# A new plan of steps for stage 1: chunk buffers, merged weight products, norms of the next tile and weight rounding

**Trace summary.** One profiled execution on the slowest core, in us unless ns is written; L12 is line 12 of the kernel. 1 busy time (PEld: TensorE's weight loads), 2 busy tenths in 40 slices (PEclk: granted clock), 3 DMA queues, 4 the chain that ended last, 5 costly groups with the idle time before them and its releaser, 6 DMA issues.

```text
span 1287.2 us, 15246 instructions; the slowest of 8 cores (1270.1 to 1287.2 us)
## 1 busy us (share of the span) xinstructions
PE 1072.7 (83%) x4592; PEld 443.3 (34%) x4592; DVE 874.5 (68%) x1256; ACT 591.3 (46%) x890; POOL 178.5 (14%) x133
## 2 busy tenths in 40 slices
PE   3756997267877898899999999999999989968875
PEld 0212332012323333344434444444444434423322
DVE  5587758686738777839785429796339792398974
ACT  3533646265774275445345433346433345233442
POOL 0090004512274332210000000000000000000000
PEclk8877998578978898899999999999999999988998
DMA  8996695677724765886897544451554443014411
GB/s 149 236 206 175 170 229 179 177 240 235 245 82 158 243 199 170 274 185 213 203 222 228 197 173 189 142 183 68 194 201 168 154 166 129 35 58 142 161 66 65
DMA packets 45711, 222.30 MB, mean 173 GB/s; under 512 B 4544, under 2 KB 6720, under 8 KB 32576
## 3 DMA queue, kind: packets, MB, share of 16 engines
q1 hardware_dynamic: 38800, 193.02, 45.2%
q0 software_dynamic: 6832, 28.31, 11.9%
HBM read 202.44 MB, written 38.80 MB: 187 GB/s over the span
## 4 chain that ended last, share of the span: by engine, by line
PE 51%; DVE 17%; DMA 14%; issue 10%; ACT 5%; POOL 2%; DVEq 0%; SPq 0%; ACTq 0%; POOLq 0%
PE PS L479 14%; PE PS L495 13%; PE PS L578 4%; DMA MB<-WQ 4%; PE PS L406 3%; PE PS L430 3%; DMA QB<-WQ 3%; PE PS L411 3%; PE PS L523 3%; PE PS L551 3%; DVE ALF L954 2%; DMA LW<-KVR 2%; DMA X<-XT 2%; PE PS L392 2%; ACT SQQ L1175 2%
## 5 line engine op out<-in xcount | busy, mean ns | idle before, releaser
L479 PE MATMUL PS<-XF,FP 128*128 128x512 bf16 x1024 | 236.6, 389 | 13.7 <-DVE X L881 6.1
L495 PE MATMUL PS<-HM,FP 128*128 128x512 bf16 x1024 | 232.7, 384 | 0.6 <-DVE X L881 0.5
L479 PEld LDWEIGHTS PS<-XF,FP 128*128 128x128 bf16 x1024 | 100.0, 100 | 144.3 <-issue 34.8
L495 PEld LDWEIGHTS PS<-HM,FP 128*128 128x128 bf16 x1024 | 100.5, 99 | 125.5 <-issue 9.9
L865 DVE SCALAR_TENSOR_TENSOR FP<-QB,PS 128x512 bf16<-128x512 f32 x128 | 81.5, 681 | 74.9 <-POOL QB L1452 36.2
L1257 ACT ACTIVATE HM<-PS,SM,QS 128x512 bf16<-128x512 f32 x128 | 96.0, 776 | 71.3 <-PE PS L479 70.9
L388 PE MATMUL PS<-SQC,ONES 128*128 128x512 bf16 x120 | 53.3, 444 | 73.6 <-ACT SQQ L1175 63.1
L881 DVE SCALAR_TENSOR_TENSOR X<-PS,QS,X 128x512 f32<-128x512 f32 x64 | 47.4, 746 | 92.2 <-PE PS L495 92.2
L833 DVE TENSOR_REDUCE MX<-MB 128x1 f32<-128x1024 f32 x64 | 75.1, 1208 | 48.9 <-DMA MB<-WQ 48.8
L1452 POOL TENSOR_SCALAR QB<-QB,QS 128x1024 f32<-128x1024 f32 x64 | 73.8, 1155 | 191.4 <-DMA QB<-WQ 190.6
L1156 ACT ACT_TABLE_LOAD x70 | 89.8, 1283 | 4.3 <-DMA SM<-SMI 3.1
(11 more groups left out here) (130 smaller groups left out, 1596.4 us busy)
## 6 DMA issues: line engine op xcount, KB each, us to landing
FP<-QD SPq DMA_DIRECT2D x48, 1024.0 KB, 5.9
MB<-WQ SPq DMA_DIRECT2D x64, 512.0 KB, 7.8
QB<-WQ SPq DMA_DIRECT2D x64, 512.0 KB, 6.2
LW<-KVRD SPq DMA_DIRECT2D x24, 768.0 KB, 4.7
QD<-FP SPq DMA_DIRECT2D x16, 1024.0 KB, 6.4
X<-XT SPq DMA_DIRECT2D x8, 1024.0 KB, 11.0
LW<-WCD SPq DMA_DIRECT2D x8, 1024.0 KB, 4.8
YT<-X POOLq DMA_DIRECT2D x8, 1024.0 KB, 4.1
```

Of the source, the lines that this page charges most:

```text
L479: ins = te.matmul(b, w[:, kk, fs], XF[:, kk, :], start=(kk == 0), stop=(kk == KT - 1))
L495: ins = te.matmul(b, w[:, kk, os_], HM[:, kk, :], start=(kk == 0), stop=(kk == 15))
```

**Old kernel.**

| | before |
|---|---|
| device time, median of 3 runs | 1290.4 us (1287.29 to 1291.11) |
| profiled execution, its own time | 1288.24 us |
| span of the trace, slowest core | 1287.2 us |
| spans of the 8 cores | 1270.1 to 1287.2 us |
| TensorE busy | 1072.7 us (83%) |
| VectorE busy | 874.5 us (68%) |
| ScalarE busy | 591.3 us (46%) |
| GpSimd busy | 178.5 us (14%) |

**Task.**

```python
def _L0_attn_ref(x, Wz, bz, Wh, bh, gamma, beta):      # gated linear recurrence
    k = jnp.einsum('btd,dh->bth', x, Wz) + bz
    log_tilde_h = _log_g(jnp.einsum('btd,dh->bth', x, Wh) + bh)
    ...
    h = jnp.exp(log_h)                                 # scan over the tokens
    out = (h - mean) * jax.lax.rsqrt(var + LN_EPS) * gamma + beta
    return out + x

def fake_quant_weight(w, bits=8):                      # L0 ffn: W_fc, W_proj
    qmax = 2.0 ** (bits - 1) - 1
    scale = jnp.max(jnp.abs(w)) / qmax                 # one scale for the whole tensor
    return jnp.clip(jnp.round(w / scale), -qmax - 1, qmax) * scale

def qat_lora_linear(x, W, b, A, B):
    return x @ fake_quant_weight(W).T + b + 2.0 * ((x @ A.T) @ B.T)
# L0 ffn: qat_lora_linear(gelu(qat_lora_linear(x, W_fc, ...)), W_proj, ...)

# L1 attn: k, v, r products of the token-shifted x, the wkv scan, product with Wo

def _L1_ffn_ref(x, weight, aux_weight1, aux_weight2, bias):
    h = jnp.einsum('btc,cd->btd', x, weight)
    h = jnp.einsum('btc,cd->btd', h, aux_weight1)
    h = jnp.einsum('btc,cd->btd', h, aux_weight2)
    return jnp.tanh(h + bias)

x = x + _L0_attn_ref(_layernorm(x), ...)
x = x + _L0_ffn_ref(_layernorm(x), ...)
x = x + _L1_attn_ref(_layernorm(x), ...)
x = x + _L1_ffn_ref(_layernorm(x), ...)
```

**Modification.**

- The chunks of the magnitude pass have six buffers for the first 24 chunks, then four. The two new buffers lie in the memory of tile 2's x. Six chunks are requested ahead of tile 1's x instead of four behind it.
- W1 of the merged products is loaded whole with A1 and A2 in tile 0; its second half lies in the memory of tile 2's x, where before it waited for the 16th product. Tile 2's x is loaded at step 2 of tile 1, behind the last merged product and chunk 23, instead of at step 12 of tile 0.
- 25 of the 32 merged products stand in tile 0 (before 18), and the last at step 1 of tile 1 (before step 6).
- The first norm of the next tile moves: tile 1's statistics from steps 1 and 2 to steps 3 and 4 of tile 0, and so on.
- The rounding units begin at step 5 of tile 1 instead of step 8, with 12 units in tile 1 (before 8); tile 0's feed-forward groups begin at step 9 of tile 1 (before step 12), and two products of its second part move from behind the last units to ahead of them.
- On GpSimd the units of a step are rounded ahead of the norm's pieces of that step.

```diff
--- before.py
+++ after.py
@@ -28,20 +28,21 @@
 NO = (0,) * STEPS
 HALF = (slice(0, 4), slice(4, 8))
 
-LN1_AT = {0: {1: range(0, 4), 2: range(4, 8)}, 1: {3: range(0, 4), 4: range(4, 8)}, 2: {5: range(0, 4), 6: range(4, 8)}}
-
-ROW1_AT = {0: 3, 1: 5, 2: 7}
-NORM1_AT = {0: {4: (0,), 5: (1,), 6: (2,), 7: (3,)}, 1: {6: (0,), 7: (1,), 8: (2,), 9: (3,)}, 2: {8: (0, 1), 9: (2,), 10: (3,)}}
+LN1_AT = {0: {3: range(0, 4), 4: range(4, 8)}, 1: {4: range(0, 4), 5: range(4, 8)}, 2: {5: range(0, 4), 6: range(4, 8)}}
+
+ROW1_AT = {0: 5, 1: 6, 2: 7}
+NORM1_AT = {0: {6: (0,), 7: (1,), 8: (2,), 9: (3,)}, 1: {7: (0,), 8: (1,), 9: (2,), 10: (3,)},
+            2: {7: (0,), 8: (1,), 9: (2,), 10: (3,)}}
 HS_LATE = {6: range(0, 4), 7: range(4, 7)}
 HS_SOON = {3: range(0, 2), 4: range(2, 4), 5: range(4, 5), 6: range(5, 6), 7: range(6, 7)}
-HS_AT = {0: HS_SOON, 1: HS_LATE, 2: {7: range(0, 7)}, 3: HS_SOON}
-
-COMP = {0: (0, 0, 0, 0, 0, 0, 0, 2, 3, 3, 3, 3, 2, 2), 1: (2, 2, 2, 2, 2, 2, 2, 0, 0, 0, 0, 0, 0, 0)}
-FILL = {0: (0, 1, 1, 2, 2, 2, 2, 2, 3, 2, 2, 2, 2, 1), 1: (3, 3, 3, 2, 2, 2, 3, 2, 3, 2, 2, 3, 2, 2),
+HS_AT = {0: HS_LATE, 1: HS_LATE, 2: {7: range(0, 7)}, 3: HS_SOON}
+
+COMP = {0: (0, 0, 0, 0, 0, 0, 0, 2, 3, 4, 4, 4, 4, 4), 1: (3, 4, 0, 0, 0, 0, 0, 0, 0, 0, 0, 0, 0, 0)}
+FILL = {0: (0, 1, 1, 2, 2, 2, 2, 2, 2, 2, 2, 2, 2, 2), 1: (3, 3, 3, 3, 2, 2, 2, 2, 3, 2, 2, 3, 2, 2),
         2: (2, 2, 2, 0, 0, 0, 0, 0, 0, 0, 0, 0, 0, 0)}
-QUANT = {1: (0, 0, 0, 0, 0, 0, 0, 0, 1, 1, 1, 1, 2, 2), 2: (1, 1, 1, 2, 2, 2, 2, 2, 2, 2, 2, 2, 2, 2),
-         3: (2, 2, 2, 2, 2, 2, 2, 2, 3, 2, 3, 2, 3, 2)}
-FFCAP = {1: (0,) * 12 + (2, 2), 2: (1,) * 8 + (3,) * 6, 3: (1, 2) * 4 + (3,) * 6}
+QUANT = {1: (0, 0, 0, 0, 0, 1, 1, 1, 1, 1, 1, 2, 2, 2), 2: (1, 1, 1, 1, 0, 2, 2, 2, 2, 2, 2, 2, 2, 2),
+         3: (2, 2, 2, 2, 2, 2, 2, 2, 2, 2, 2, 2, 2, 2)}
+FFCAP = {1: (0,) * 9 + (1, 1, 1, 2, 2), 2: (1, 1, 1, 1, 1, 1, 1, 1, 2, 2, 2, 3, 3, 3), 3: (1, 2) * 4 + (3,) * 6}
 POST_Q, POST_F = 2, 3
 FC_IN_L = (("fc", 24), ("fc", 25))
 
@@ -83,6 +84,13 @@
 
     w, r = divmod(c, 32)
     return (r // 16) * 8 + 4 * w + (r % 16) // 4, r % 4
+
+
+MAX_SIX = 24
+
+
+def max_buf(c):
+    return c % 6 if c < MAX_SIX else (c - MAX_SIX) % 4
 
 
 def quant_buf(n):
@@ -188,13 +196,13 @@
 
     X = [at("X%d" % t, t * 16 * KB, [P, KT, N], F32) for t in range(NT)]
 
-    MB = [at("MB%d" % i, (48 + 4 * i) * KB, [P, D], F32) for i in range(4)]
+    MB = [at("MB%d" % i, (48 + 4 * i if i < 4 else 24 + 4 * i) * KB, [P, D], F32) for i in range(6)]
     WZb = at("WZB", oW, [P, 2, KT, N], BF16)
     WHb = at("WHB", oW + 16 * KB, [P, 2, KT, N], BF16)
     H = at("H", oH, [P, KT, N], F32)
     XB = [at("XB%d" % i, oXB + 8 * KB * i, [P, KT, N], BF16) for i in range(2)]
     A1b = at("A1B", oQS, [P, KT, D], BF16)
-    W1b = [at("W1B%d" % i, o, [P, KT, N], BF16) for i, o in enumerate((oLO, oFP))]
+    W1b = [at("W1B%d" % i, o, [P, KT, N], BF16) for i, o in enumerate((oLO, 32 * KB))]
     A2b = at("A2B", oFP + 8 * KB, [P, KT, D], BF16)
     WCe = at("WCE", oFP + 8 * KB, [P, KT, D], BF16)
     PPb = at("PPB", oHM, [P, KT, D], BF16)
@@ -260,7 +268,7 @@
     W1D = [ev("w1_in%d" % h, 16) for h in range(2)]
     LORD, WCO = ev("lor_in", 16), ev("wc_out", 16)
     L1S = [ev("l1_w_out%d" % i, 16) for i in range(10)]
-    MBD = [ev("max_in%d" % i, 16) for i in range(4)]
+    MBD = [ev("max_in%d" % i, 16) for i in range(6)]
     QBD = [ev("quant_in%d" % i, 16) for i in range(4)]
     QDO = [ev("quant_out%d" % i, 16) for i in range(3)]
     XNO = [ev("x2n_out%d" % i, 16) for i in range(2)]
@@ -652,7 +660,7 @@
             stream[NT - 1, step] = []
             for n in units:
                 lora(n)
-                if n > 57:
+                if n > 59:
                     pr(0, 1, n - 58)
         turn[0] = (NT, 0)
         stream[NT, 0] = []
@@ -825,12 +833,12 @@
                 ve.tensor_mul(out[:, hs, :], H[:, hs, :], bc(bq, 4)).then_inc(XH.mark(t, i), 1)
 
         def reduce(c):
-            vw.wait_ge(*MBD[c % 4].at(c))
+            vw.wait_ge(*MBD[max_buf(c)].at(c))
             vw.wait_ge(*CONST.at())
             col = c % 32
             if c == 32:
                 vw.wait_ge(*MXALL.at("fc"))
-            ve.tensor_reduce(MX[:, col:col + 1], MB[c % 4][:], AX.X, OP.max, apply_absolute_value=True).then_inc(RED.mark(c), 1)
+            ve.tensor_reduce(MX[:, col:col + 1], MB[max_buf(c)][:], AX.X, OP.max, apply_absolute_value=True).then_inc(RED.mark(c), 1)
             if col == 31:
                 vw.wait_ge(*RED.at(c))
                 if c == 63:
@@ -1076,18 +1084,19 @@
                         late.append((hf, num))
 
 
+        pr_add(0, 1, 0)
+        pr_add(0, 1, 1)
         quant(56)
         quant(57)
         var_rows("x", NT - 1)
         quant(58)
         x1_sub(NT - 1)
         quant(59)
-        pr_add(0, 1, 0)
         x1_scale(NT - 1)
-        for m in range(1, 5):
-            quant(59 + m)
+        for m in range(2, 6):
+            quant(58 + m)
             pr_add(0, 1, m)
-        for m in range(5, KT):
+        for m in range(6, KT):
             pr_add(0, 1, m)
 
 
@@ -1451,7 +1460,7 @@
             gw.wait_ge(*QSC.at(w, "inv2"))
             ge.tensor_scalar(QB[b][:], QB[b][:], QS[:, o + 1:o + 2], MAGIC, OP.mult, OP.add).then_inc(QR.mark(n), 1)
 
-        gw.wait_ge(*XIN[0, 1].at())
+        gw.wait_ge(*XIN[0, 0].at())
         for h in range(2):
             cast(WZD[h], WZb[:, h], WZ[h])
             cast(WHD[h], WHb[:, h], WH[h])
@@ -1467,11 +1476,9 @@
                     cast(A1D, A1b[:], A1T)
                     cast(A2D, A2b[:], A2I)
                     cast(W1D[0], W1b[0][:], W1T[0])
+                    cast(W1D[1], W1b[1][:], W1T[1])
                 for _ in range(COMP.get(t, NO)[s]):
                     ncomp += 1
-                    if ncomp == 16:
-                        gw.wait_ge(*PC.at(15))
-                        cast(W1D[1], W1b[1][:], W1T[1])
                     if ncomp == 24:
 
                         gw.wait_ge(*PC.at(23))
@@ -1480,10 +1487,10 @@
                     nfill += 1
                     if nfill in (32, 64):
                         max_one("fc" if nfill == 32 else "pr")
+                for n in quant_at[t, s]:
+                    quant_round(n)
                 for j in NORM1_AT.get(t, {}).get(s, ()):
                     norm1(t + 1, j)
-                for n in quant_at[t, s]:
-                    quant_round(n)
         for s in range(post):
             for n in quant_at[NT, s]:
                 quant_round(n)
@@ -1510,9 +1517,11 @@
 
         def max_load(c):
             j, u = max_of(c)
-            if c >= 4:
-                yw.wait_ge(*RED.at(c - 4))
-            sy.dma_start(out=MB[c % 4][:], in_=WQ[j, :, u * D:(u + 1) * D]).then_inc(MBD[c % 4].mark(c), 16)
+            b = max_buf(c)
+            before = [p for p in range(c) if max_buf(p) == b]
+            if before:
+                yw.wait_ge(*RED.at(before[-1]))
+            sy.dma_start(out=MB[b][:], in_=WQ[j, :, u * D:(u + 1) * D]).then_inc(MBD[b].mark(c), 16)
 
         def quant_load(n):
             j, u = divmod(n, 4)
@@ -1578,26 +1587,27 @@
         x_half(0, 0)
         x_half(0, 1)
         yw.wait_ge(*WHD[0].at())
+        for c in range(6):
+            max_load(c)
         x_half(1, 0)
         x_half(1, 1)
-        for c in range(4):
-            max_load(c)
-        nload, ncomp, nquant = 4, 0, 0
+        nload, nfill, nquant = 6, 0, 0
         for t in range(NT + 1):
             for s in range(STEPS if t < NT else post):
-                for _ in range(FILL.get(t, NO)[s] if t < NT else 0):
-                    if nload < 64:
-                        max_load(nload)
-                        nload += 1
-                if (t, s) == (0, 12):
+                nfill += FILL.get(t, NO)[s] if t < NT else 0
+                ahead = 6 if nfill < MAX_SIX - 6 else 4
+                while nload < min(64, nfill + ahead):
+                    max_load(nload)
+                    nload += 1
+                if (t, s) == (1, 2):
+                    yw.wait_ge(*RED.at(MAX_SIX - 1))
+                    yw.wait_ge(*PC.at(31))
                     x_half(2, 0)
                     x_half(2, 1)
-                for _ in range(COMP.get(t, NO)[s] if t < NT else 0):
-                    ncomp += 1
-                    if ncomp == 32:
-                        yw.wait_ge(*CE.at(31))
-                        for h in range(2):
-                            sy.dma_start(out=WCD[h], in_=WCe[:, :, h * N:(h + 1) * N]).then_inc(WCO.mark(h), 16)
+                if (t, s) == (1, 4):
+                    yw.wait_ge(*CE.at(31))
+                    for h in range(2):
+                        sy.dma_start(out=WCD[h], in_=WCe[:, :, h * N:(h + 1) * N]).then_inc(WCO.mark(h), 16)
                 if 0 < t < NT - 1 and s == 12:
                     x2n_store(t)
                 for n in quant_at[t, s]:
@@ -1607,7 +1617,7 @@
                     while nquant < 64 and nquant <= n + ahead:
```

(2 more changed lines are left out.)

**After the run.** Change in run time: +1.3%.

The changed kernel takes 1308.3 us (median of 4, 1302.7 to 1312.6) against 1290.8 us before (median of 4, 1287.3 to 1292.0): the ratio is 1.0127, with a 95% interval of 1.008 to 1.0173. It is slower, where faster was forecast.

A forecast was written before the change was run, and what follows sets the result against it. Stage 1 was taken as paced by in-order lists waiting for each other, not by one engine. Terms -16 - 9 - 3 + 5 + 8 gave -15 us, so 1275 us, range 1254 to 1297.

The forecast's parts named there:

- A third of the 48 us of chunk loads on the chain of waits, 16 us, is saved: Stage 1, VectorE's chunk loads: six chunks ahead of tile 1's x save about 16 of 48 us.
- Rounding ahead of the norm's pieces and earlier units bring 9 us: Stage 1, VectorE's 36.2 us of waits for GpSimd: a quarter, 9 us, is saved.
- Merged products in idle time and a shorter tail bring 3 us: Tile 0's norms and stage 1's tail: filling idle TensorE time and moving two feed-forward products out save 3 us.
- W1's second half costs 5 us and tile 2's x 8 us: Stage 1 loads: half of W1's 10 us transfer is felt, 5 us; tile 2's x may hold ScalarE about 8 us.
- Stage 2 swallows nothing: Stage 2: TensorE works there nearly without a break, so no term of the -15 us sum should be swallowed.
- The strongest way to the other side: Stage 1: buffers save nothing, tile 1's and tile 2's x each stall statistics 8 to 10 us; about 1302 us; slower 0.19.

**Why the prediction was wrong.**

The main cause of the loss is one row of the table that places tile 0's feed-forward groups, and the prediction gave it no term: of the moved products it counted only the two that leave stage 1's tail. That is the step that failed first. The changed kernel takes 1.0127 of the kernel before (1.008 to 1.0173). With only that row's products in tile 2 put back where they had been, and everything else left changed, it takes 1.0027 (0.9995 to 1.0058), and the stretch from tile 2's last scan to tile 3's first, the one place where the traces drift apart by more than 10 us, goes from 96.3 us to 84.3 us (before: 84.1). Two things happen in it:

- Four of tile 0's second feed-forward products were spread as two and two over steps 9 and 10. The third waits for a PSUM bank that VectorE empties only behind `h_add` (its eight additions of the normalised scan output to x), 13.3 us in the slowest core, and the statistics of x stand behind it and its neighbour on TensorE's list. The same split made alone in the kernel before brings the same wait (9.3 us) and lengthens the stretch by 5.9 us; put back alone in the changed kernel, it gives 5.3 us (96.3 to 91.0).
- Two more products stand at step 13, ahead of a low-rank product that VectorE needs before it may go on to tile 3's first gate. Putting them back to the next tile's steps 0 and 1 too gives the other 6.7 us (91.0 to 84.3).

The prediction's steps, one by one:

- *A third of the 48 us of chunk loads on the chain of waits, 16 us, is saved.* The step failed. The chunks' part of the chain did shrink by about 15 us (9.6 to 6.9% of the first 560 us), but that of the loads of x grew by about 21 us (3.8 to 7.6%), and the sum had no term for tile 1's x. VectorE's wait for chunks fell by 30 us, from 48.8 to 18.5 us, and tile 0's last scan came at 95.3 us instead of 94.6. Tile 1's x, now behind six chunks, was waited for from its issue at 27.8 us to 63.7 us on the chain; ScalarE stood 19.2 us for it and VectorE up to 14.7 us for ScalarE's gate. One wait was turned into another, in a window in which the DMA engines stay full (share 1.01 before, 1.02 after). That bytes were the limit there is read from that share; no run took bytes away.
- *Rounding ahead of the norm's pieces and earlier units bring 9 us.* The gain did not arrive. In the changed kernel VectorE's wait for rounded units fell only from 36.2 to 28.4 us. With the rounding units and the feed-forward groups placed as before and everything else changed, the order on GpSimd and the steps of the norm's pieces among it, the stretch from tile 2's last scan to tile 3's first took 77.7 us against 84.1, 6.4 us less; no run tells which of these parts does it. I expected the two halves, order and earlier units, to add up; together with the moved products they did not.
- *Merged products in idle time and a shorter tail bring 3 us.* Too small for the tail of stage 1, which fell from 88.4 to 81.0 us, 7.4 us. A gain of the products is not seen: tile 1's first scan came 5.1 us later and its last 7.8 us later; no run separates them from the other moves there.
- *W1's second half costs 5 us and tile 2's x 8 us.* The x of tile 2 cost nothing that shows: of ScalarE's 20.0 us of waits for x, 19.2 are tile 1's. Some 8 us were lost up to tile 1's last scan (6.4 with units and groups placed as before), and no run gives W1's part of it. With units and groups as before, tile 2's first scan was 3.4 us late, tile 2's norms were shorter by 6.4 us, and the end of the kernel was not measurably late (0.9985, 0.9959 to 1.0012).
- *Stage 2 swallows nothing.* It took 702.3 us before and 705.7 us after, and 703.8 and 704.2 us in the two kernels that were level with the one before within their intervals. It gave nothing back, and the 3.4 us more are a small part of the loss.
- *The strongest way to the other side* named stalls by tile 1's x and tile 2's x of 8 to 10 us each, and 1302 us. The time was near, the reason was not the main one. The first stall came, 19.2 us long, but is not what makes the kernel slower: it is as long (18.4 us) in the kernel with units and groups put back, which is not slower than before.

A plausible rival is not the main cause. VectorE's `h_add` became 5 to 8 us longer in two tiles while GpSimd's norm pieces ran beside it. With the pieces put ahead of GpSimd's units `h_add` went back to 6.2 and 5.4 us, and the kernel got slower, to 1.018 (1.0143 to 1.0216), as VectorE then waited for the units. And with all products back, `h_add` was still 13.1 and 13.9 us long while the stretch was as short as before and the kernel at 1.0027. Its length is not free all the same: the addition that frees the bank stands right behind it (a wait of 13.3 us in the changed kernel, but 9.3 us where the split was made alone and `h_add` took 7.7 us), and the kernel with units and groups back, where it took 5.4 us in tile 2, has the shortest stretch, 77.7 us. No run shortened `h_add` and left the units in time, so what it costs by itself is not known.

What stays open is how the remaining 7 to 8 us up to tile 1's last scan divide between tile 1's x, W1's second half, the denser merged products and tile 1's later norm. It was not tried. With units and groups as before the end was not measurably late, but with only the products back the trace still ended 7.1 us late (median of the cores).

**What to carry to other kernels.**

When work is dealt out over steps by tables and engines run their lists in order, price every moved item by what stands behind it on its list and by which buffer it takes, not by its duration: a few products of about 4.6 us each (18.5 us for four) were only reordered here, and cost 12 us. A product that needs a bank which another engine frees only behind a long block of its own must not stand ahead of the statistics which that engine needs next. Where several lists change at once, compare the starts of the same instructions in both traces tile by tile first; a wait total that falls by 30 us says nothing until the next milestone has moved too.

**What the runs showed of the hardware.**

A VectorE `scalar_tensor_tensor` with both full-size inputs in SBUF (X<-H,SM,X, 128 x 512 f32) takes 0.74 us alone and up to 2.83 us while GpSimd runs its element-wise pieces on SBUF, each of which takes 2.1 to 2.4 us alone and up to 2.8 us beside it:

```profile
L816 DVE SCALAR_TENSOR_TENSOR X<-H,SM,X x32: 739/744/2833, 122.3 to 536.3; 128x512 f32<-128x512 f32 x32
L810 DVE SCALAR_TENSOR_TENSOR H<-H,SM,PS x32: 739/743/748, 114.7 to 528.6; 128x512 f32<-128x512 f32 x32
```

The three numbers behind x32 are the shortest, the median and the longest in ns.

The same operation with one input in PSUM (H<-H,SM,PS) kept 0.74 to 0.75 us, also beside the same GpSimd work. The Trainium skill, in SBUF — State Buffer, section Who interferes with whom, says that a VectorE instruction with two SBUF inputs contends with a GpSimd instruction that reads SBUF, one with at most one SBUF input, outside the two-port modes, does not, and the ports that the two share are an exclusive lock. The durations here agree: the longest addition, 2.83 us, is about one GpSimd piece of 2.1 us and the addition's own 0.74 us. How much of the kernel's time it cost is not shown.
